# A bias term sent through memory, the first weight group spread straight out of PSUM, and a routing chain in pieces

**Trace summary.** One profiled execution on the slowest core, in us unless ns is written; L12 is line 12 of the kernel. 1 busy time (PEld: TensorE's weight loads), 2 busy tenths in 40 slices (PEclk: granted clock), 3 DMA queues, 4 the chain that ended last, 5 costly groups with the idle time before them and its releaser, 6 DMA issues.

```text
span 187.1 us, 3209 instructions
## 1 busy us (share of the span) xinstructions
PE 180.4 (96%) x1164; PEld 167.2 (89%) x1164; DVE 132.2 (71%) x330; ACT 81.9 (44%) x171; POOL 53.0 (28%) x51
## 2 busy tenths in 40 slices
PE   6899999999999979999999999999999999999993
PEld 6779899999989969999888999999999999999992
DVE  2787189987899997333685767777776778775563
ACT  3593599887888473260232322232223211132110
POOL 4323042202435928020132225222341122220000
PEclk9955899999999975699999999999999999999999
DMA  5699973272313206000000320126111111102104
GB/s 132 153 313 297 296 151 101 60 243 96 74 41 110 54 4 228 0 0 4 0 0 0 105 119 5 56 70 270 56 56 56 56 60 60 52 21 99 56 0 168
DMA packets 8094, 17.41 MB, mean 93 GB/s; under 512 B 1032, under 2 KB 1808, under 8 KB 7568
## 3 DMA queue, kind: packets, MB, share of 16 engines
q1 hardware_dynamic: 7488, 16.67, 28.6%
q10 hardware_dynamic: 592, 0.55, 1.1%
HBM read 13.02 MB, written 4.19 MB: 92 GB/s over the span
## 4 chain that ended last, share of the span: by engine, by line
PE 86%; DVE 10%; issue 2%; ACT 1%; POOL 0%; POOLq 0%
PE bank L997 30%; PE bank L833 11%; PE bank L965 7%; PE bank L874 6%; PE bank L845 6%; PE bank L908 4%; PE bank L808 4%; PE bank L810 3%; PE bank L818 3%; DVE xg L511 3%; PE bank L913 2%; PE bank L784 2%; PE bank L795 2%; PE bank L884 1%; DVE ysum L544 1%
## 5 line engine op out<-in xcount | busy, mean ns | idle before, releaser
L833 PEld LDWEIGHTS bank<-small,hact 128*128 128x128 f32 x256 | 33.2, 205 | 1.2
L833 PE MATMUL bank<-small,hact 128*128 128x64 f32 x256 | 32.8, 285 | 0.0
L470 ACT ACTIVATE g<-top 128x1 f32<-128x1 f32 x16 | 4.7, 295 | 55.6 <-DVE top L717 55.6
L382 ACT ACTIVATE hact<-bank,h_bias 128x512 f32<-128x512 f32 x32 | 20.5, 683 | 12.7 <-PE bank L810 12.4
L511 DVE TENSOR_TENSOR xg<-xn,xg 64x1024 fp32r<-64x1024 f32 x16 | 21.7, 1357 | 1.4 <-ACT xg L335 1.0
L997 PE MATMUL bank<-mxh,x1h 128*128 128x392 f32 (+1 forms) x64 | 20.6, 322 | 0.0
L997 PE MATMUL bank<-mxh,wb_h 128*128 128x392 f32 (+1 forms) x64 | 20.5, 321 | 0.0
L997 PE MATMUL bank<-mxl,x1h 128*128 128x392 f32 (+1 forms) x64 | 19.9, 311 | 0.0
L997 PE MATMUL bank<-mxl,wb_h 128*128 128x392 f32 (+1 forms) x64 | 19.9, 311 | 0.0
L997 PE MATMUL bank<-mxh,wb_l 128*128 128x392 f32 (+1 forms) x64 | 19.9, 311 | 0.0
L997 PE MATMUL bank<-mxh,x1l 128*128 128x392 f32 (+1 forms) x64 | 19.9, 310 | 0.0
(11 more groups left out here) (139 smaller groups left out, 385.1 us busy)
## 6 DMA issues: line engine op xcount, KB each, us to landing
xn<-in_x SPq DMA_DIRECT2D x16, 256.0 KB, 3.8
out<-wbase SPq DMA_DIRECT2D x15, 256.0 KB, 2.0
xt<-in_x_t SPq DMA_DIRECT2D x2, 1024.0 KB, 5.2
w_nat<-in_x_t SPq DMA_DIRECT2D x2, 1024.0 KB, 5.0
wbase<-in_W_base SPq DMA_DIRECT2D x4, 256.0 KB, 5.8
w_nat<-in_W SPq DMA_DIRECT2D x4, 256.0 KB, 8.1
xt<-in_dft SPq DMA_DIRECT2D x1, 512.0 KB, 4.5
b_t<-in_B SPq DMA_DIRECT2D x2, 256.0 KB, 6.6
```

What stands on the lines that cost most here:

```text
L382: a.activation(hact[:, t % 3, j, :], bank_a[j][:, :], ACT.Gelu, bias=h_bias[:, 2 * t + j:2 * t + j + 1]).then_inc(h_ready, 1)
L833: last = mm(bank_y[t % 3][:, k * P + j * 2 * C:k * P + (j + 1) * 2 * C], hact[:, t % 3, j, k * P:(k + 1) * P], w2_blk, start=True, stop=True)
```

**Starting point.**

- three runs: 187.58, 189.03, 193.83 us; median 189.03
- profiled execution: 189.22 us, span 187.1 us
- busy: TensorE (PE) 180.4 us (96%), VectorE (DVE) 132.2 (71%), ScalarE (ACT) 81.9 (44%), GpSimd (POOL) 53.0 (28%)
- mean granted TensorE clock: 0.945
- chain that ended last: PE 86%, DVE 10%, issue 2%, ACT 1%
- `layer_h` of tile 0 starts: 11.05 us
- `layer_h` of tile 1 starts: 20.19 us
- `layer_h` of tile 2 starts: 23.90 us
- `layer_h` of tile 3 starts: 27.50 us
- load of one x tile (256 KB), issue to landing: 3.8 us, median of 16
- four stand-in matmuls before the last `finish` (line 1026): 0.60 us

**Reference program.**

```python
def _L0_cond_ref(x, session_ids, channel_counts, seq_lens, W_sess, b_sess, W2, b2):
    xm = x * cmask[:, :, None]
    W, b = W_sess[session_ids], b_sess[session_ids]
    h = jax.nn.gelu(jnp.einsum('bct,bch->bht', xm, W) + b[:, :, None], approximate=False)
    out = jnp.einsum('bht,hs->bst', h, W2) + b2[None, :, None]
    return out * tmask[:, None, :]

def _L0_ffn_ref(x, A, B, Wr):            # x here is the output of the function above
    logits = flat @ Wr.T                 # 4 experts, top 2, softmax of the two
    mid = jnp.einsum('tf,erf->ter', flat, A)
    ...
# x = x + _L0_ffn_ref(_L0_cond_ref(x, ...), ...)
# x = x + _L1_ffn_ref(_L1_cond_ref(x, ...), ...)
```

**Change tried.**

- `product_rest` and its 32 matmul records go. ScalarE saves `kept` only after the Gelu of tile 0; SyncE writes it to a buffer in HBM, waits, and reads it back into `mid` four times, each spread to 32 partitions. `save_mid` now multiplies by b2 and adds in one instruction. These issues and their waits stand on SyncE's queue ahead of B1, the base weight and the x tiles from 3 on.
- The weights of group 0 are not copied to `w_dup` first: ScalarE (6 copies) and VectorE (3 products) write them into `wg_low` and `wg_up` right from PSUM.
- x tile 0 is loaded on ScalarE's queue, tile 1 at once on SyncE's. The splits of both stand ahead of the time masks and of the sum of the expert coefficients.
- TensorE runs 9 stand-in matmuls after the gather of group 0; `product_kept` comes after `layer_h(0)` and `product_g` after `layer_y(0)`.
- The routing chain of the first eight tiles is cut into four pieces of about three instructions at t = 10 to 13 (10 and 11 before), its gates at t = 14 (12 before); the splits of W come at t = 11 to 14 (9 to 12 before), and `turn_gm(0)` one step later.
- At the end the transpose for tile 15 moves into `multiply`, ahead of `finish(14)`, and the four matmul records before `finish(15)` go.

```diff
--- before.py
+++ after.py
...
     LANG_BIAS, SCALE0, SCALE1, NEG = 5.0, 4.0, 2.0, -3.0e38
-    WARM_UP, KEEP_UP = 9, 2
-    PER_BANK = 7
+    WARM_UP, KEEP_WARM = 8, 9
     FOLD = D // 2
...
     x_groups = x.rearrange("(g j b) c t -> (b c) g j t", j=2, b=QB // 2)
+    kept_rows = nc.dram_tensor("kept_rows", (QB, NT, NM), fp32, kind="Internal").ap()
     out_tiles = out.rearrange("(g b) c t -> (b c) g t", b=QB)
...
             sp.dma_start(id_b[:, :], ids).then_inc(ids_in, 16)
-            load_x(0)
-            sp.wait_ge(x_in[0], 16)
             load_x(1)
+            sp.wait_ge(x_in[1], 16)
             sp.dma_start(dft_sb, dft).then_inc(dft_in, 16)
             load_x(2)
+            sp.wait_ge(kept_saved, 1)
+            sp.dma_start(kept_rows.rearrange("b t n -> t b n"), kept[:, :]).then_inc(kept_out, 16)
             sp.dma_start(enc[:, :], enc_in_).then_inc(enc_in, 16)
+            sp.wait_ge(kept_out, 16)
+            for b in range(QB):
+                sp.dma_start(mid[b * C:(b + 1) * C, :, :], kept_rows[b, :, :].partition_broadcast(C)).then_inc(kept_in, 16)
             sp.dma_start(b1_t[:, :, :], b1_in_).then_inc(b1_in, 16)
...
-            def spread_ident(a, b):
-                g.tensor_copy(spot[:, a * C:b * C].rearrange("p (b c) -> p b c", c=C),
-                              ident[:, a:b].unsqueeze(2).to_broadcast([P, b - a, C])).then_inc(spot_ready, 1)
-            pool.wait_ge(ident_ready, 1)
-            spread_ident(0, PER_BANK * QB)
-            g.memset(w_dup[:, 1, :, :, :], 0.0).then_inc(zero_low, 1)
+            g.memset(wg_low[:, 0, :, :, :, :].bitcast(fp32), 0.0).then_inc(zero_wg, 1)
             pool.wait_ge(select0_ready, 2)
             g.memset(wsum[:, :, :], 0.0).then_inc(sum_zeroed, 1)
-            spread_ident(PER_BANK * QB, NB)
+            g.memset(w_dup[:, 1, :, :, :], 0.0).then_inc(zero_low, 1)
             pool.wait_ge(wsum_step, NE + 1)
...
             a = nc.scalar
+            act.dma_start(xn[:, 0, :, :], x_groups[:, 0, :, :]).then_inc(x_in[0], 16)
             act.dma_start(w_sess[:, :, :], w_sess_in).then_inc(sess_in, 16)
...
-            def save_rest(n):
-                act.wait_ge(rest_done, n + 1)
-                rest, tiles = rest_banks[n]
-                a.activation(mid[:, tiles.start:tiles.stop, :].rearrange("p n m -> p (n m)"), rest[:, 0:len(tiles) * NM], ACT.Copy,
-                             scale=b2_col).then_inc(rest_saved, 1)
+            def spread_first():
+                act.wait_ge(gather_done, 1)
+                act.wait_ge(zero_wg, 1)
+                got = bank_gather[0:HP, :].rearrange("p (n a h) -> p n a h", n=GT, a=2)
+                for b in range(2):
+                    a.activation(wg_low[0:HP, 0, 0, :, b, :], got[:, :, 1, :], ACT.Copy, scale=pair[0:HP, b:b + 1]).then_inc(spread0_a, 1)
+                for half in range(2):
+                    for b in range(2):
+                        a.activation(wg_up[half * HP:(half + 1) * HP, 0, 0, :, b, :], got[:, :, 0, :], ACT.Copy,
+                                     scale=pair[0:HP, b:b + 1]).then_inc(spread0_a, 1)
...
             split_x(0)
-            double_low(0)
-            act.wait_ge(kept_done, 1)
-            a.activation(kept[:, :], bank[7][0:NB, 0:NM], ACT.Copy).then_inc(kept_saved, 1)
-            double_up(0, 0)
-            double_up(0, 1)
+            split_x(1)
+            spread_first()
             act.wait_ge(hbias_done, 1)
...
                 a.activation(h_bias[k * H:(k + 1) * H, :], bank_hbias[k * H:(k + 1) * H, k:NB:2], ACT.Copy).then_inc(hbias_saved, 1)
-            split_x(1)
-            save_rest(0)
             act.wait_ge(hbias_saved, 2)
...
                 if t == 0:
-                    save_rest(1)
-                    save_rest(2)
+                    act.wait_ge(kept_done, 1)
+                    a.activation(kept[:, :], bank[7][0:NB, 0:NM], ACT.Copy).then_inc(kept_saved, 1)
+                if t == 1:
                     act.wait_ge(g_done, 1)
                     a.activation(even[:, :], bank_g_t[:, 0:FOLD], ACT.Copy).then_inc(even_saved, 1)
-                if t == 1:
+                if t == 2:
                     act.wait_ge(g_sum, 2)
...
                     double_up(DOUBLE_UP_AT[t], 1)
-                if t == 2:
+                if t == 3:
                     act.wait_ge(enc_in, 16)
...
                     a.activation(b1_h[:, :, :], b1_t[:, :, :], ACT.Copy).then_inc(b1h_ready, 1)
-                if t == 3:
+                if t == 5:
                     act.wait_ge(ax_in, 16)
...
-                    split_w(t - 9)
-                if t == 11:
+                if 11 <= t < 11 + NC:
+                    split_w(t - 11)
+                if t == 13:
                     tanh0(0)
...
+            def spread_first():
+                dve.wait_ge(gather_done, 1)
+                dve.wait_ge(zero_wg, 1)
+                got = bank_gather[HP:P, :].rearrange("p (n a h) -> p n a h", n=GT, a=2)
+                wide = [HP, GT, 2, H]
+                for wg, part, half in ((wg_low, 1, 0), (wg_up, 0, 0), (wg_up, 0, 1)):
+                    v.tensor_tensor(wg[half * HP:(half + 1) * HP, 0, 1, :, :, :], got[:, :, part, :].unsqueeze(2).to_broadcast(wide),
+                                    pair[HP:P, :].unsqueeze(1).unsqueeze(3).to_broadcast(wide), ALU.mult).then_inc(spread0_b, 1)
             def spread_low(k):
...
                 if t == 0:
-                    dve.wait_ge(rest_saved, 3)
-                v.tensor_tensor(mid[:, t, :], mid[:, t, :], bank_mid[:, 0:NM], ALU.add).then_inc(mid_saved, 1)
+                    dve.wait_ge(kept_in, 16 * QB)
+                v.scalar_tensor_tensor(mid[:, t, :], mid[:, t, :], b2_col, bank_mid[:, 0:NM], ALU.mult, ALU.add).then_inc(mid_saved, 1)
...
+                    first_hot(r0[1], s0[1], r0[2])
+                    then0(v.scalar_tensor_tensor(r0[3][:, :, :], r0[2][:, :, :], NEG, logits0(batch), ALU.mult, ALU.add))
+            def rank_second(batch, part):
+                if part == 0:
+                    first_equal(r0[3][:, :, :], s0[2], r0[0], r0[1])
+                else:
+                    first_hot(r0[1], s0[3], r0[4])
+                    v.tensor_tensor(s0[4][:, :], s0[2][:, :], s0[0][:, :], ALU.subtract).then_inc(gap0_ready, 1)
...
+            split_x(0)
+            spread_first()
+            split_x(1)
             for k in range(NC):
                 v.tensor_scalar(t_mask[:, k, :], seq_b, t_col[:, k:k + 1], None, ALU.is_gt).then_inc(prep, 1)
-            split_x(0)
-            spread_low(0)
-            spread_up(0)
             dve.wait_ge(coef_in, 16)
...
                     add_wb(t - 6)
-                if t == 10:
-                    rank_first(0)
-                if t == 11:
-                    rank_second(0)
-                if t == 12:
+                if t in (10, 11):
+                    rank_first(0, t - 10)
+                if t in (12, 13):
+                    rank_second(0, t - 12)
+                if t == 14:
                     gate0(0)
-                if t == 13:
+                if t == 15:
                     v.tensor_copy(b0_l[K0:P, :], zero_rows).then_inc(b0l_ready, 1)
...
             add_delta(0, 0)
-            rank_first(1)
+            rank_first(1, 0)
+            rank_first(1, 1)
             m1_low(1)
             add_delta(0, 1)
-            rank_second(1)
+            rank_second(1, 0)
+            rank_second(1, 1)
             m1_low(2)
...
             gate_h(NT - 1)
+            scale_h(NT - 1)
             output(NT - 3, 0)
-            scale_h(NT - 1)
             output(NT - 3, 1)
+            ght_low(NT - 1)
             output(NT - 2, 0)
-            ght_low(NT - 1)
             output(NT - 2, 1)
...
+            def product_kept():
+                pe.wait_ge(small_ready, 16)
+                pe.wait_ge(prep, NC)
+                for k in range(NC):
+                    last = mm(bank[7][0:NB, 0:NM], t_mask[:, k, :], routers[:, k, :], start=(k == 0), stop=(k == NC - 1))
+                last.then_inc(kept_done, 1)
             def product_g():
...
                 pe.wait_ge(dft_in, 16)
+                pe.wait_ge(kept_saved, 1)
                 pe.wait_ge(wsum_step, NE + 1)
...
                 pe.wait_ge(xl_ready, t + 1)
-                pe.wait_ge(up_ready, 2 * (t // GT) + 2)
-                pe.wait_ge(low_ready, 2 * (t // GT) + 2)
+                if t >= GT:
+                    pe.wait_ge(up_ready, 2 * (t // GT))
+                    pe.wait_ge(low_ready, 2 * (t // GT))
+                elif t == 0:
+                    pe.wait_ge(spread0_a, 6)
+                    pe.wait_ge(spread0_b, 3)
                 for j in range(2):
...
-            def product_rest(n):
-                pe.wait_ge(spot_ready, 1 + (n >= 1))
-                rest, tiles = rest_banks[n]
-                for k, t in enumerate(tiles):
-                    last = mm(rest[:, k * NM:(k + 1) * NM], spot[0:NB, t * P:(t + 1) * P],
```

(94 more changed lines are left out.)

**Effect.**

| | before | changed |
|---|---|---|
| median | 188.31 us (4 runs) | 197.37 us (4 runs) |
| profiled execution | 189.22 us, span 187.1 | 196.05 us, span 193.6 |
| mean granted TensorE clock | 0.945 | 0.938 |
| TensorE busy | 180.4 us (96%) | 175.3 us (91%) |

What follows compares the result with a forecast made beforehand. TensorE, busy 96% of the span, was taken to bound the kernel. 189.0 us less 4.5 (middle) and 0.6 (end), plus 0.1, with 0 for the front, gave 184.0 us, range 180.0 to 189.0.

Steps and rivals of the forecast that it cites:

- Front: Start of the kernel up to `layer_h(3)`: `product_rest` goes, but little reaches the end; 0, between 2 us gained and 3 lost.
- one more stall in the front: At gather(1), near 14 to 17.5 us: it stalls on GpSimd's select for group 1, which takes 3.07 us.
- The clock behind the stall: Rival, from gather(1) and x tile 3: clock drop past 30 us, 4 to 5 us lost, 192 us; no chance given.
- Middle: 68 to 77.5 us: routing pieces and later W splits remove idle and half clock; 6 us, chance near three quarters.
- End: End of the kernel: the four stand-in records go and the transpose is out of the way, 0.6 us won.

**Why the prediction was wrong.**

The forecast was 184.0 us with a range of 180 to 189, faster by over 2% most likely. The kernel took 197.37 us in place of 188.31, 4.8% slower.

**The main cause.** The input tiles stand in one order on SyncE's DMA queue, and the change put a round trip through memory into it, with two waits, ahead of B1, the base weight and x tile 3. Tile 3 was issued at 24.26 us in place of 11.20 and landed at 32.6 in place of 18.8; TensorE stood still for 10.7 us, and then ran at half clock until about 46 us. `layer_h` of tile 4 was 12.0 us late, that of tile 12 was 13.3. With only the order of the loads changed, so that tiles 3 and 4 go ahead of the trip, the same kernel took 182.2 us in place of 195.8, with no wait over 2.5 us on TensorE, and was 3.1% faster than before.

**Front, the step that failed.** The prediction named this path: x tile 3 behind the trip, landing 3.8 us after its issue, two splits, and `layer_h(3)` at 27.8 us, so a front that gives nothing and loses 3 us at worst. It came at 36.3 us. The terms:

| term | predicted | measured |
|---|---|---|
| issue of x tile 3 | 21.5 us | 24.26 us |
| issue to landing | 3.8 us | 8.37 us |
| landing to `layer_h(3)` | 2.5 us | 3.7 us |

(The two splits, of 1 and 1.2 us, make 2.2 us; 2.5 is what the forecast of 27.8 us leaves.)

- The issue: the trip waits for `kept`, which waits for `layer_h(0)`, and this started at 13.65 us in place of 11.05. x tile 0 had been put ahead of the session weights on ScalarE's queue; these landed at 5.9 us in place of 3.5, and the first gather waited 2.6 us for what is made of them. Behind the gather came the 9 new stand-in matmuls. The copies that `layer_h(0)` needs were done at 11.7 us, but TensorE was in the stand-ins until 14.0: 18 records, at the lower clock, of 0.234 us each. So about 2 us of this lateness are theirs, an estimate from the trace; no run left them out. The prediction has no term for either.
- The landing, the largest miss: 3.8 us was the median over all 16 tiles, most of which are loaded when the DMA engines are nearly idle. Tile 3 had 1.25 MB issued within 2.4 us ahead of it, and the DMA share was 0.84 to 1.06 while it was under way. The price stood in the trace before: there tile 3 was issued right behind the same 1.25 MB and took 7.59 us, tiles 4 and 5 took 7.95 and 9.54. With the changed kernel's tile 3 alone moved ahead of these loads it took 6.1 us, and tile 4 behind them 8.0. In the run with the better order, too, the tile issued just ahead of them took 4.06 us and the next one, behind them, 8.16. The Trainium skill, in "DMA: Bandwidth & Descriptors", section "Queues, rings and completion order", says that SyncE's queue has one ring on each of the same 16 DMA engines, and that on each engine descriptors are consumed in ring order. By that a load starts behind those issued before it, and these times agree.
- From landing to use: the Gelu of tile 2 stands behind the split of tile 3 in ScalarE's program, with five copies in between, and TensorE waited for that Gelu. The second split of tile 3 ended at 35.0 us, `layer_h(3)` started at 36.3.

The forecast had one more stall in the front, at the gather of the second group, near 14 to 17.5 us. It did not come: that wait was 0.2 us.

**The clock behind the stall** was named as the strongest way to the other side (192 us) but had only a tail of the chances. That rival had the price of the clock right (4 to 5 us), but it had no wait of 10.7 us, and it let the middle keep its half clock, which in fact went. With the stall filled with stand-in matmuls the granted clock stayed at 1.00 and the loss behind it was 4.4 us smaller. The Trainium skill, in "TensorE: Matmul & The Clock Gate", section "HAM oscillation — how this bites in real kernels", describes waits for a DMA that throttle TensorE again; here 10.7 us of waiting did so.

**Middle, right in the traces, smaller over several executions.** Routing in pieces of three with W's splits two tiles later was to take away an idle time and a half-clock stretch, 6 us if it works and 4.5 in the mean. Both are gone (the stretch was 10.2 us by the clock records, 9.4 in the forecast), and between tiles 12 and 15 the trace shows 6.2 us won. With this part alone put into the old kernel these tiles take the same 10.84 us in place of 16.99, and the traced execution is 5.5 us shorter. But over several executions it gives 3.2 us (ratio 0.983, 0.974 to 0.991). The forecast took its worth from the one traced execution, and the old kernel does not pay the half clock of the middle every time: three of five executions took 187.6 to 187.9 us at a mean clock of 0.997 or 0.998, two took 189.2 to 189.4 at 0.945, as the traced one. What the stretch costs a whole execution is not shown, as the executions may differ at the start as well. That VectorE was late because its small instructions stretched beside GpSimd is borne out by the durations: three of 0.95, 1.19 and 1.20 us before, 0.19 us after. The Trainium skill, in "SBUF — State Buffer", section "Who interferes with whom", says that a VectorE instruction with two SBUF inputs contends with a GpSimd instruction that reads SBUF, for a port pair that it calls an exclusive lock. The trace agrees: inside GpSimd's run of splits from 60.6 to 65.4 us the one-input reduction took 0.18 us and the two-input instructions 0.95 and 1.19. How much is due to the pieces and how much to W's later splits was not tried apart.

**End, right.** 0.6 us were forecast for the stand-in records and the moved transpose; from the first `multiply` to the end the traces show 0.6 us won.

**What the front could give.** The front was forecast to give 0 between 2 us gained and 3 lost. With the loads in a better order it leads by 1.6 us up to tile 5 and by 0.6 from tile 9 on. By the trace the other 1 us begins to go where ScalarE waits 2.9 us for x tile 6, which now stands behind the base weight: the order of the loads again, though no run tried this place alone. Nor did a run take `product_rest` out by itself.

**What to carry to other kernels.**

A wait put into a queue that issues DMAs delays everything behind it: write down for each later load when it is issued, what was issued just ahead of it, and when its user comes, and take its duration from loads with the same pile ahead, not from the median of all. Such a load stood in the trace before (7.6 us against a median of 3.8). A late load costs twice, once as the stall and once as half clock behind it (here 8.8 and 4.4 us). And an engine that works in program order passes a late load on to work that did not need it, as the Gelu here: look at what stands behind the instruction that waits.

**What the runs showed of the hardware.**

First, the page shows full clock where no clock was recorded. In the run with the loads in the better order PEclk is 9 in all slices and the mean clock 1.000, but the first clock record of its trace is at 16.38 us. Until then its stand-in matmuls took 0.234 us a record (18 in 4.21 us), and `layer_h(0)` took twice as long as `layer_h(1)`:

```profile
8.00:12.00 4.00, 4.00 (x18) 3.76 (x19) 3.06 (x5) 2.19 (x6) 0.71 (x2) 1.00 0.60 181
```
```profile
10.30 4.21 PE L947 MATMUL bank<-ident 128*128 128x128 f32 x18
...
15.58 0.63 PE L848 MATMUL bank<-xg,wg_low 128*128 128x512 f32 x1
...
17.21 0.39 PE L848 MATMUL bank<-xg,wg_low 128*128 128x512 f32 x1
```

In the changed kernel 18 stand-ins took the same 4.21 us from 9.79 us on, where a clock of 0.50 is recorded, and at 1.00, where stand-ins filled the stall, 92 of them took 10.49, 0.114 us each. So TensorE was at the lower level here up to 16.4 us, and a mean clock flatters an execution whose first record comes late: with the middle part alone in the old kernel, the executions with a mean of 1.00 took 186.0 and 186.1 us, those with 0.972 and 0.963 took 183.7 and 184.7. Durations of matmuls are the surer sign. Second, 17 KB to memory took 1.81 us with the DMA engines nearly free (share 0.16) and 7.05 us from another queue with the engines full (share 1.06). Third, executions of one kernel differ in whether a half-clock stretch comes at all (mean clock 0.945 or 0.997), so a trace of one execution can show a stretch that most others do not have.
